# Graph network on one core: the last normalisation of a node block and its store, moved into the next turn

## The diff under test

In the third stage the second normalisation of a node block (`normed` into X) leaves pair 7 of its turn and is done as `affine_node_out` in the next turn, behind the additions of the third pair (p == 2), before DVE's node register is loaded anew (p == 3). ACT's store of the block leaves the end of the turn too, for p == 4 of the next; ACT's node register is now loaded there, behind the store, and no longer at p == 0. The clearing of the accumulator stays at the end of the turn. The first turn with node work is written out on its own, as it has no earlier block to finish, and the last blocks are finished behind the loop. GpSimd, TensorE and the DMA queue of SyncE have the same program as before.

```diff
-                if p == 7:
-                    dve.wait_ge(S["std2"], i + 1)
-                    normed(par, X_(node_block() if b is None else b), v_).then_inc(S["xs"], 1)
+
+            def affine_node_out(i, par, b):
+
+                v_ = (xs, xT.rearrange("p s k n -> p s (k n)"))[par][:, 1, :]
+                dve.wait_ge(n[2]["std2"], i + 1)
+                normed(par, X_(node_block() if b is None else b), v_).then_inc(n[2]["xs"], 1)
...
-            def edge2_turn(c, first=False, last=False, node=False):
+            def edge2_turn(c, first=False, last=False, node=False, node_out=False):
...
                         add_pair(c, p - SUM_LAG)
+                    if node_out and p == SUM_LAG - 1:
+                        affine_node_out(c - (NODE + 1), 0, None)
                     if node:
                         affine_then_norm(p, c - NODE, 0, None)
...
-                with dve.Fori(NODE, TURNS - 1) as c:
-                    ch.enter(c - NODE, 6)
-                    edge2_turn(c, node=True)
-                    ch.leave(TURNS - 1 - NODE)
-                edge2_turn(TURNS - 1, last=True, node=True)
+                edge2_turn(NODE, node=True)
+                with dve.Fori(NODE + 1, TURNS - 1) as c:
+                    ch.enter(c - (NODE + 1), 6)
+                    edge2_turn(c, node=True, node_out=True)
+                    ch.leave(TURNS - 2 - NODE)
+                edge2_turn(TURNS - 1, last=True, node=True, node_out=True)
                 add_pair(TURNS - 1, PAIRS - 3)
                 message(TURNS - 1, PAIRS - 1)
                 add_pair(TURNS - 1, PAIRS - 2)
                 add_pair(TURNS - 1, PAIRS - 1)
+                affine_node_out(TURNS - 1 - NODE, 0, None)
                 load_node(0)
                 dve.wait_ge(done[2], TILES + BODY)
                 for p in range(3, PAIRS):
                     affine_then_norm(p, TURNS - NODE, 0, None)
                     affine_then_norm(p, LASTB, 1, LASTB)
+                affine_node_out(TURNS - NODE, 0, None)
+                affine_node_out(LASTB, 1, LASTB)
...
+            def node_stored(i):
+
+                b = node_block()
+                store(2, t_x3, b, X_(b), "xs", i + 1)
+
             def node_turn(i):
 
-                b = node_block()
                 act.wait_ge(n[2]["u"], i + 1)
-                clear_sum(2, b)
-                store(2, t_x3, b, X_(b), "xs", i + 1)
-
-            def act_turn(c, last=False, node=False):
+                clear_sum(2, node_block())
+
+            def act_turn(c, last=False, node=False, node_out=False):
                 for p in range(PAIRS):
-                    if node and p == 0:
+                    if node_out and p == 4:
+                        node_stored(c - (NODE + 1))
+                    if node and p == 4:
                         load_node(0, c)
...
-            with act.Fori(NODE, TURNS - 1) as c:
-                act_turn(c, node=True)
-            act_turn(TURNS - 1, last=True, node=True)
+            act_turn(NODE, node=True)
+            with act.Fori(NODE + 1, TURNS - 1) as c:
+                act_turn(c, node=True, node_out=True)
+            act_turn(TURNS - 1, last=True, node=True, node_out=True)
+            node_stored(TURNS - 1 - NODE)
             load_node(0, TURNS)
```

## The program it belongs to

```python
ei = jnp.concatenate([x[src], edge_attr], axis=-1)
core = jnp.maximum(ei @ W1 + b1, 0.0) @ W2 + b2
gate = jax.nn.sigmoid(ei @ Wg + bg)
msg = gate * core
agg = jax.ops.segment_sum(msg, dst, num_segments=x.shape[0])
out = agg + x
mu = jnp.mean(out, axis=-1, keepdims=True)
var = jnp.var(out, axis=-1, keepdims=True)
out = (out - mu) * jax.lax.rsqrt(var + EPS) * gamma + beta
...
x = _layernorm(x + _L2_gnn_ref(x, ...), axis=-1)
```

## The kernel as it stood

| | |
|---|---|
| time, median of 3 runs | 7733.22 us (7726.76 to 7734.43) |
| the profiled execution | 7729.34 us, span 7727.6 us |
| busy: TensorE, VectorE, ScalarE, GpSimd | 70%, 57%, 23%, 65% of the span |
| first second normalisation of a node block, in turn 5 | starts 3838.8 us after the span's start |
| last such normalisation of the stage, behind its loop | starts 5552.7 us after the span's start |

### One profiled run, no edit

One profiled execution on the slowest core, in us unless ns is written; L12 is line 12 of the kernel. 1 busy time (PEld: TensorE's weight loads), 2 busy tenths in 40 slices (PEclk: granted clock), 3 DMA queues, 4 the chain that ended last, 5 costly groups with the idle time before them and its releaser, 6 DMA issues.

```text
span 7727.6 us, 126813 instructions
## 1 busy us (share of the span) xinstructions
PE 5415.4 (70%) x22602; PEld 3743.3 (48%) x22602; DVE 4394.5 (57%) x11913; ACT 1767.5 (23%) x3253; POOL 5029.3 (65%) x5181
## 2 busy tenths in 40 slices
PE   6999466666000466667999999999876767666665
PEld 3444234344000234334988888888644444344443
DVE  7700366665000365665777777777656666566666
ACT  3545111111000000001433333333211211133332
POOL 0477777777777777776444444444477777677775
PEclk9999687787555788887999999999866767676766
DMA  6454344444100344445555455555433333444444
GB/s 175 143 159 149 78 113 113 113 112 105 6 3 3 87 118 119 118 119 116 143 134 133 131 133 133 133 133 133 106 109 112 112 111 112 94 117 118 118 118 96
DMA packets 806729, 865.04 MB, mean 112 GB/s; under 512 B 582365, under 2 KB 627251, under 8 KB 794021
## 3 DMA queue, kind: packets, MB, share of 16 engines
q0 software_dynamic: 251904, 656.71, 31.7%
q1 hardware_dynamic: 498374, 60.19, 5.4%
q10 hardware_dynamic: 56412, 147.72, 5.1%
HBM read 713.27 MB, written 148.72 MB: 112 GB/s over the span
## 4 chain that ended last, share of the span: by engine, by line
PE 35%; issue 17%; POOL 15%; DMA 14%; DVE 9%; DVEq 6%; SPq 2%; POOLq 0%; ACT 0%; ACTq 0%
PE ps L1357 16%; POOL r_src L426 11%; PE ps L1439 6%; DVEq L755 4%; DMA arena<-t_h,rec 3%; PE ps L1450 3%; POOL arena L450 3%; DVE acc L788 3%; DMA arena<-t_rel,rec 3%; DMA rec<-r_dst 2%; DMA arena<-t_x,rec 2%; DMA arena<-t_y,rec 2%; DVE onehot L781 2%; PE ps L1416 2%; PE ps L1375 1%
## 5 line engine op out<-in xcount | busy, mean ns | idle before, releaser
L1357 PE MATMUL ps<-arena,onehot 128*128 128x256 f32 (+1 forms) x4992 | 2000.0, 527 | 1637.1 <-DMA arena<-t_h,rec 739.7
L1357 PEld LDWEIGHTS ps<-arena,onehot 128*128 128x128 f32 x4992 | 1103.6, 250 | 2461.7 <-issue 1593.2
L788 DVE TENSOR_TENSOR acc<-acc,ps 128x256 f32 (+1 forms) x3328 | 1400.1, 421 | 1213.2 <-PE ps L1357 1156.5
L450 POOL DMA_INDIRECT arena<-t_pg,rec x832 | 815.3, 980 | 1016.7 <-DMA rec<-r_dst 413.6
L426 POOL DMA_INDIRECT r_src<-scat x800 | 951.6, 1190 | 517.8 <-issue 509.6
L781 DVE TENSOR_SCALAR onehot<-lane,rec 128x128 f32<-128x128 f32 x2496 | 745.5, 311 | 898.7 <-DMA rec<-r_src 615.6
L450 POOL DMA_INDIRECT arena<-t_y,rec x832 | 796.4, 957 | 292.2 <-issue 194.8
L450 POOL DMA_INDIRECT arena<-t_rel,rec x832 | 793.7, 954 | 282.9 <-issue 214.7
L450 POOL DMA_INDIRECT arena<-t_h,rec x832 | 791.9, 952 | 266.3 <-issue 216.3
L450 POOL DMA_INDIRECT arena<-t_x,rec x832 | 794.2, 955 | 262.7 <-issue 161.8
L1357 PE MATMUL ps<-arena,early 128*128 128x256 f32 x1664 | 647.5, 519 | 452.8 <-DMA arena<-t_rel,rec 237.2
(11 more groups left out here) (184 smaller groups left out, 8338.7 us busy)
## 6 DMA issues: line engine op xcount, KB each, us to landing
t_rel<-arena ACTq DMA_DIRECT2D x98, 1024.0 KB, 4.1
rec<-r_dst SPq DMA_DIRECT2D x1664, 3.0 KB
early<-in_edge_attr SPq DMA_DIRECT2D x832, 32.0 KB
arena<-t_rel,rec POOLq DMA_INDIRECT x832
arena<-t_h,rec POOLq DMA_INDIRECT x832
arena<-t_pg,rec POOLq DMA_INDIRECT x832
arena<-t_x,rec POOLq DMA_INDIRECT x832
arena<-t_y,rec POOLq DMA_INDIRECT x832
```

Of the source, the lines that this page charges most:

```text
L450: pool.indirect_dma_start(out=G[:, s, 0:width], out_offset=None, in_=table, in_offset=bass.IndirectOffsetOnAxis(ap=r[:, column:column + 1] ...
L788: V.tensor_tensor(a, a, bank[:, 0:width], ALU.add).then_inc(done[L], 1)
L1357: T_.matmul(ps[j % 4][:, 0:width], rows_of, G[:, j % U, 0:width], start=True, stop=True).then_inc(summed[L], 1)
```

## On the chip

Run time went down by 2.4%.

| | before | after |
|---|---|---|
| time, median of 4 runs each | 7733.34 us (7726.76 to 7734.43) | 7542.09 us (7537.66 to 7547.59) |
| span of the profiled execution | 7727.6 us | 7538.1 us |
| ratio | | 0.9755, 95% interval 0.9738 to 0.9772 |

What follows compares the result with a forecast made beforehand. TensorE was taken to bound the third stage at 33.0 us a turn. Removing 3.95 us from each of 47 turns, 186 us, with next to nothing given back, made 7733 - 186 = 7547 us, range 7525 to 7605.

Steps and rivals of the forecast that it cites:

- The main cause: Last pair of third-stage turns with node work: VectorE waits 4.5 us for GpSimd's second 1/sqrt, behind six next-turn gathers.
- TensorE sets the pace, at 33.0 us a turn: Third stage: TensorE busy throughout at clock 1.00, two pairs in 8.25 us, eight in 33.0; with node work 37.1.
- Stall and slow products make up the 4 us: Third-stage turn: TensorE loses 2.4 us waiting, then runs at half clock, twelve products taking 2.56 us instead of 1.42.
- The 1/sqrt would be there long before: Asked for three pairs later, some 12 us, GpSimd's second 1/sqrt should be finished and VectorE's wait vanish.
- The sum: Third stage: 3.95 us saved in each of 47 turns, 186 us, taking 7733 to 7547 us.
- The small discount for things given back: Third stage: next to nothing given back; the moved 0.4 us normalisation fits VectorE's slack, gathers keep up.
- The way to the other side: Third stage: never-pausing TensorE granted only 0.85 clock, 38.8 us a turn, kernel 7813 us; chance of slower 0.01.

## Review

### Why the prediction was right

Forecast were 7547 us, with a range of 7525 to 7605, and a gain of 186 us; measured were 7542.09 us and a gain of 191 us.

**The main cause.** DVE waited 4.5 us in each turn with node work for GpSimd's second 1/sqrt, which stood behind six gathers of the next turn, and the residual halves that TensorE needs next stood behind that wait in DVE's queue. This wait, not the place of the normalisation, is what the change removed. Three kernels show it. With DVE and ACT unchanged and the 1/sqrt placed two gathers earlier, the kernel took 7539.5 us, the gain of the whole change. With the normalisation in the next turn, but one pair earlier than in the changed kernel and the 1/sqrt four gathers later, so that DVE waited 5.4 us a turn again, it took 7734.8 us, 1.0003 of before. With ACT's store moved alone it took 7727.1 us, 0.9997 of before. The 1/sqrt wasn't late by an overfull queue: in the turn at 4536 us of the trace before, GpSimd stood idle for 2.88 us ahead of the fifth gather, until the indices of the next four tiles had landed, and then ran two gathers in 2.2 us ahead of the 1/sqrt. The Trainium skill, in "PSUM — Partial Sum Buffer", section "Engine vs sequencer instructions", says that the queues of ScalarE, VectorE and GpSimd are strict FIFO. The trace agrees for VectorE: it ran nothing in the 4.54 us before the normalisation at 4539.87, though TensorE had started the last of the products that DVE takes next at 4535.0 and ScalarE had finished the upper halves of the hidden values at 4535.4, when the wait had just begun.

**TensorE sets the pace, at 33.0 us a turn.** Right. After the change it is busy for 400 of 400 us at a granted clock of 1.00, against 371 us at 0.96, and a turn takes 33.0 us instead of 37.0, over 44 turns. The bound was read from two undisturbed pairs of a disturbed turn, 8.25 us, and it held for whole turns.

**Stall and slow products make up the 4 us.** Right, and the split is now measured: 2.4 us of stall, 0.3 us for the first product behind it (0.50 us instead of 0.23), and 1.2 to 1.3 us for the clock, as a mean over the turns. When nine more products of TensorE filled most of the stall, DVE's wait stayed, the clock stayed at 1.00 in the stretch of 400 us that was 0.96, twelve products behind the stall took 1.42 us instead of 2.56, and the kernel took 7670.3 us, 60 us less, with more work. In the unfilled kernel nine of the ten turns whose stall wasn't followed by a lower clock took 35.2 to 35.9 us, and the 34 whose stall was took 36.9 or more. The lower level is 1.2 GHz of the two, 1.2 and 2.4 GHz: twelve products in 2.56 us are 0.213 us each, instead of 1.42/12 = 0.118. The Trainium skill, in "TensorE: Matmul & The Clock Gate", Part 1 ("The HAM clock gate"), has the throttled clock as the default and activity as what releases it; by that rule work put into the stall should keep the clock up, and the filled kernel agrees with it: 1.00 instead of 0.96.

**The 1/sqrt would be there long before.** Right: it was done 6.9 us before DVE asked for it three pairs later. The change has more room than it needs; 0.74 us was enough in the kernel with the earlier 1/sqrt.

**The sum.** The forecast took 3.95 us for 47 turns, 186 us, and didn't say where the 3.95 came from: its rows gave 37.1 - 33.0 = 4.1, or 193 us. The third stage itself gained 186.6 us, and the other 2.9 us of the 189.5 between the two spans arose ahead of it, where both kernels are the same. By the starts of the normalisations a turn became 4.03 us shorter, and 186.6/4.03 makes 46.3 turns, not 47. So the size of the gain was well founded, and that it fits within 1 us is luck: the term was a little low and the number of turns a little high. The small discount for things given back wasn't needed: DVE's fuller pairs, 335 of 400 us busy instead of 295, and the higher DMA share, 0.58 instead of 0.50, held nothing up.

**The way to the other side.** The prediction's strongest counter-case was that TensorE, without pauses, would be granted a lower clock, 0.85. It didn't come true: the clock was 1.00 over 1200 us on end. It was behind the pauses that it fell.

### What to carry to other kernels

When one engine hands a tiny result to another, look at what stands ahead of it in the producer's queue and what stands behind the wait in the consumer's: here a 0.6 us operation stood behind two gathers too many and behind a wait for their indices, which cost 190 us, and moving it up by these two gathers or asking for it three pairs later cured it equally well. The share of busy time doesn't show this: GpSimd was busy for 65% of the span, and late in part by idle time of its own. Before rearranging work, find out whether its place or its wait costs, by moving the producer alone; it is often one number. Count a stall of TensorE with the slow products behind it, which here made 2.4 us into 4. An agreement of a forecast with the measured time is worth checking stage by stage: 2.9 us of this gain came from stages that weren't changed.

### What the runs showed of the hardware

TensorE's granted clock fell behind stalls as short as 2.2 us (at 4578.50 us of the trace before, twelve products then took 2.29 us), but not behind one of 2.30 us at 4727.58, and in all it stayed at 1.00 in ten of 44 turns with such a stall, so the stall's length alone doesn't say whether the clock falls. Nor does it fall at the same place: behind the stall that ended at 4690.41 the first ten of the twelve products still started 0.12 us apart, while behind the one that ended at 4763.39 all twelve started 0.21 us apart. Nine products that had no use, put into the stall, made the kernel 60 us faster.

The row of the stall at 4578.50, from the chain that ended last of the kernel before, and what follows it:

```profile
4578.50 0.50 PE ps L1434
4579.00 2.29 PE ps L1439 x12
```
